# Seven more dummy matmuls at the front of the first layer of a four-layer kernel

**Profile.** How to read it: one execution, slowest core, us unless ns; L and a number is a source line. 1 busy time by engine, 2 the same in 40 slices (tenths; PEclk the granted TensorE clock), 3 DMA queues, 4 the chain that set the end, 5 groups by cost and what they waited for, 6 DMA issues and landing times. The chain is left out here.

```text
span 168.2 us, 3737 instructions; the slowest of 8 cores (165.2 to 168.2 us)
## 1 busy us (share of the span) xinstructions
PE 147.8 (88%) x1491; PEld 95.6 (57%) x1491; DVE 118.2 (70%) x250; ACT 81.6 (49%) x173; POOL 38.7 (23%) x52
## 2 busy tenths in 40 slices
PE   7669986899999997999998899999988999999640
PEld 7557563776675894633587486676786232234430
DVE  6759997469997468484679324533667999987654
ACT  3059999587666536532315553354007755360001
POOL 7637289325558000030000000000000000026000
PEclk9969999599999999999999999999999999999998
DMA  5799910000000000000000000000000103470001
GB/s 145 195 226 243 258 58 4 0 2 0 4 0 0 4 0 0 4 6 0 6 0 0 0 4 0 0 4 0 4 0 2 35 0 45 43 40 4 0 2 62
DMA packets 5770, 5.89 MB, mean 35 GB/s; under 512 B 1260, under 2 KB 5042, under 8 KB 5752
## 3 DMA queue, kind: packets, MB, share of 16 engines
q1 hardware_dynamic: 5752, 5.65, 16.5%
HBM read 4.73 MB, written 0.26 MB: 30 GB/s over the span
## 5 line engine op out<-in xcount | busy, mean ns | idle before, releaser
L655 PE MATMUL S<-RK,LQ 128*128 128x256 f32 x64 | 18.7, 415 | 1.7 <-DVE D L442 1.3
L368 POOL TENSOR_TENSOR E<-E,inv 128x512 f32<-128x512 f32 x15 | 15.6, 1041 | 15.8 <-DVE inv L452 15.7
L1207 POOL TENSOR_TENSOR sums<-sums,lifted 128x512 f32<-128x512 f32 x1 | 1.3, 1281 | 77.2 <-DVE lifted L1288 77.2
L918 PE MATMUL acc<-xs,w1s 96*32 96x256 f32 (+1 forms) x216 | 15.9, 451 | 0.3 <-DVE xs L807 0.3
L1046 ACT ACTIVATE z<-b2y,bias 128x138 f32<-128x138 f32 x32 | 9.4, 377 | 12.7 <-PE b2y L1083 12.6
L1010 DVE COPY g<-b2g 74x512 f32<-74x512 f32 x8 | 5.5, 687 | 14.1 <-PE b2g L1103 14.1
L655 PEld LDWEIGHTS S<-RK,LQ 128*128 128x128 f32 x64 | 11.2, 197 | 6.5 <-issue 3.7
L437 DVE TENSOR_REDUCE mx<-S 128x8 f32<-128x512 f32 x16 | 10.8, 678 | 4.5 <-PE S L658 4.3
L918 PEld LDWEIGHTS acc<-xs,w1s 96*32 96x32 f32 x216 | 6.9, 110 | 9.2 <-issue 5.4
L535 ACT ACTIVATE E<-D 128x512 f32<-128x512 f32 x16 | 10.0, 626 | 3.0 <-DVE D L442 2.9
L182 ACT ACTIVATE root<-mv,eps 128x1 f32<-128x1 f32 x4 | 1.2, 296 | 21.1 <-DVE mv L168 21.1
(11 more groups left out here) (222 smaller groups left out, 317.2 us busy)
## 6 DMA issues: line engine op xcount, KB each, us to landing
RK<-in_biasr SPq DMA_DIRECT2D x8, 256.0 KB, 6.3
xw<-in_xw SPq DMA_DIRECT2D x2, 256.0 KB, 2.8
x<-in_x SPq DMA_DIRECT2D x1, 512.0 KB, 8.9
spread_y<-head_tanh SPq DMA_DIRECT2D x1, 256.0 KB
own_mask<-head_sig SPq DMA_DIRECT2D x8, 32.0 KB, 3.4
out<-y SPq DMA_DIRECT2D x2, 128.0 KB, 1.8
w3p<-in_w3p SPq DMA_DIRECT2D x1, 192.0 KB
w3m<-in_w3m SPq DMA_DIRECT2D x1, 192.0 KB
```

The costliest lines, as they stand in the source:

```text
L368: nc.gpsimd.tensor_tensor(per_group(E[i % NW]), per_group(E[i % NW]), spread_out(inv[i % 2]), ALU.mult)\
L655: last = nc.tensor.matmul(bank, LQ[r][p][:, w, :, :].rearrange("p b q -> p (b q)"), RK[r][p][:, w, :], start=True, stop=mask is None)
L918: last = nc.tensor.matmul(acc[half][g][C * b:C * b + C, columns], wts[:, 3 * g + row, :], xs[:, b, rows.start + row:rows.stop + row, :].re ...
```

**Starting point.**

| what | value |
|---|---|
| time, median of 2 runs | 169.76 us (169.48 to 170.03) |
| time of the profiled execution | 169.96 us |
| its span on the slowest core, core 0 | 168.2 us |
| spans of the eight cores | 165.2 to 168.2 us |
| TensorE busy, share of the span | 147.8 us, 88% |
| VectorE busy | 118.2 us, 70% |
| ScalarE busy | 81.6 us, 49% |
| GpSimd busy | 38.7 us, 23% |
| core 0: the ten dummies of the front | from 1.11 us, for 4.63 us |
| core 0: projections start | 9.73 us, after 1.52 us of idle time, released by R |

**Task.**

```python
x = jnp.roll(x, (-SHIFT, -SHIFT), axis=(2, 3))
qkv = jnp.einsum('bchw,oc->bohw', x, qkv_w)
...
attn = jnp.einsum('wnqd,wnkd->wnqk', q, k) * SCALE
attn = attn + bias[None]
attn = attn.reshape(B, nW, NH, N, N) + mask[None, :, None]
attn = jax.nn.softmax(attn, axis=-1).reshape(B * nW, NH, N, N)
out = jnp.einsum('wnqk,wnkd->wnqd', attn, v)
...
out = jnp.einsum('bchw,oc->bohw', out, proj_w) + proj_b[None, :, None, None]
```

**Patch.** Three dummies are added to the ten ahead of the matmul that sums the statistics, two to the four behind it, and two new ones are issued behind the last projection and ahead of the first scores. These two write to S1, which the scores of the second window write after them.

```diff
@@ -599,11 +599,11 @@
         @block.tensor
         def _(pe):
             pe.wait_ge(s["warm_set"], 1)
-            keep_warm(nc, S[0], warm_in[:, :], 10)
+            keep_warm(nc, S[0], warm_in[:, :], 13)
             pe.wait_ge(s["channel_ready"], 1)
             pe.wait_ge(keep["placed_stats"], 1)
             norm.tensor(nc, A)
-            keep_warm(nc, S[0], warm_in[:, :], 4)
+            keep_warm(nc, S[0], warm_in[:, :], 6)
             pe.wait_ge(s["id_ready"], 1)
             pe.wait_ge(s["w_loaded"], 16)
 
@@ -700,6 +700,7 @@
                 pe.wait_ge(s["r_ready"], i + 1)
                 project(i, windows, wk, KEY_BANKS, s["k_done"])
                 project(i, windows, wq, QUERY_BANKS, s["q_done"])
+            keep_warm(nc, S[1], warm_in[:, :], 2)
             scores(0, 0, 0)
             scores(1, 0, 1)
             pe.wait_ge(s["v_loaded"], 16)
```

**Estimate beforehand.** Small steps on VectorE, ScalarE and GpSimd pace the front, where TensorE loses clock; the slowest core counts. Span 168.2 to 167.0 us, less 0.2 us given back: 169.76 - 1.0 = 168.8 us, range 167.4 to 170.1.

**After the run.** The kernel now needs 0.53% less time.

The kernel with seven more dummies takes 168.56 us (median of 20 runs, 167.69 to 169.22), against 169.43 us for the kernel before, timed again beside it (19 runs). The ratio is 0.9947, with a 95% interval of 0.993 to 0.9965: 0.9 us less, a gain that is clear of the noise and far inside 2%. Ratios, intervals and counts of core spans leave out the few slow runs, in which one die was over 1% longer at a lower granted clock, or the whole run over 1.5% longer than the fastest.

What follows compares the result with a forecast made beforehand.

Steps and rivals of the forecast that it cites:

- Gaps filled, full rate, scores near 12.6 us: Front of first layer: most cores keep full clock through the projections; scores up to 1.1 us earlier on core 0.
- No dummy on the path: Front waits of 1.12, 1.52 and 0.38 to 1.47 us: seven dummies at 0.28 us each fit at full clock.
- A second loss stays and names the slowest core: Near 28 us, untouched by the change: a core like core 4, ending at 167.0 us, becomes the new slowest.
- The sum: Whole span: 168.2 to 167.0 us, -1.2 us, less 0.2 us for cores that still drop; 169.76 - 1.0 = 168.8 us.
- The step that was off: Front: filling the gaps with all seven dummies keeps most cores' clock; core 0's granted 0.50 during projections marks the loss.
- The way to the other side: Front: dummies at low clock take twice as long, four to six delay real matmuls by 0.5 to 1 us; 170.6 us.

**Why the prediction was right, and where a step of it was off.**

**The main cause.** Before the change most cores ran the projections at half TensorE's rate: in the profile, the first one took 1.19 us on six of eight cores. With the change it took 0.67 us on all eight. A core at half the rate there ended some 0.6 to 1.5 us late, and one that lost its rate again near 30 us, which costs 1.6 us on its own, ended past 167.25 us. Before, 37 of 160 core spans were that long, after the change 3 of 168. The slowest of the eight cores fell from 167.8 to 166.8 us (medians). With only the three dummies ahead of the statistics the kernel took 168.51 us against 169.52 us beside it, which is all of the gain, and all eight cores of the profile kept the full rate. With only the two behind the statistics it took 168.64 us, nearly the same, though two cores of the profile still lost the rate. With only the two between projections and scores it took 169.67 us, which is no gain.

**Gaps filled, full rate, scores near 12.6 us.** The prediction expected core 0's scores to start 1.1 us earlier, at 12.6 us. They started at 12.61 us, and between 12.60 and 12.99 us on the eight cores. The number is right, but it took all of core 0's 1.1 us for clock, and that was in part luck. Three other cores with the low rate started their scores only 0.52 us late. Core 0's other 0.57 us came from a step of VectorE that took 0.73 us instead of 0.16 beside a copy on GpSimd. The change does not touch that: in the profile after it, core 6 had the same delay, and core 0 happened not to.

**No dummy on the path.** The prediction set 0.28 us for each against the waits they stand in. In the row behind the statistics it was 0.26 us at the full rate (1.57 us for six), and idle time was left behind this row and behind the two dummies ahead of the scores on every core of the profile. Right for these two places. The three dummies added ahead of the statistics cost more than the 0.84 us that the prediction counted, as much of that row runs before the rate has risen: ten dummies took 4.24 to 4.63 us on the eight cores, thirteen took 4.52 to 5.92 us. On two cores they ran right up to the statistics' matmul and made the scores 0.13 us late. At the low rate the last two can be on the path too: with only the two dummies ahead of the scores added, one core started its scores at 13.56 us instead of about 13.12.

**A second loss stays and names the slowest core.** The prediction took a core that keeps its rate at the front and loses it near 28 us as the new slowest, at 167.0 us. It was 166.8 us in the profile and in the median of 21 runs. Right, and shown by removal: five more dummies in the two gaps at 26 and 28 us, on top of the change, brought all cores of the profile to 165.1 to 165.3 us and the time to 167.11 us. Two losses that sit on different cores in different executions don't simply add. Filling the later gaps alone gave 168.40 us, the front alone 168.56, both 167.11 us: the ratios 0.9941 and 0.9947 multiply to 0.989, and together they measured 0.9856, as each alone leaves a slowest core that suffers the other.

**The sum.** 1.0 us less was forecast, 0.87 us was measured (169.43 to 168.56), and 168.56 against the predicted 168.8 us. Part of that nearness is chance. The forecast started from the 169.76 us of two runs, and more runs of the kernel before gave 169.43. It took the slowest core to fall from 168.2 us, and then gave back 0.2 us for which it named no row; the usual slowest core before ended at 167.8 us, so that the two inaccuracies nearly cancel (167.8 - 166.8 = 1.0 us).

**The step that was off.** The prediction credited all three groups with the kept clock, and read from the clock column which core had lost. Both were too coarse. One group is enough: the first alone gave 168.51 us, the second alone 168.64. And the column missed a form of the loss: before the change, core 3 had 1.00 there at the front, and yet its four dummies behind the statistics took 2.04 us instead of 1.12 and its first projection 1.19 us. Up to there it had never reached the full rate. Its ten dummies ended 4.63 us after they began, and it went idle before it sped up. Over all profiles with ten dummies in that row, 6 of 32 cores had not sped up by the end of the statistics' matmul, and with thirteen none of 24. So the three dummies seem also to do what the prediction didn't name: they keep TensorE busy until the rate has risen. With seven dummies instead of ten, six of eight cores had not reached it at 6.86 us (0.63 us and more for the statistics' matmul, against 0.39), and the kernel took 169.82 us against 169.41.

Nor does the length of the wait, which the prediction set out to fill, sort the cores. In the three profiles with ten dummies ahead of the statistics and four behind, 11 cores whose wait ahead of the statistics was 1.11 to 1.44 us lost the full rate by the projections, while 3 with 1.11 us and 4 with 1.51 to 1.68 us kept it (the other 6 had not reached it). After the change one core still waited 1.23 us and kept it. That the added dummies keep the rate is shown; by which of the two, the longer row or the shorter wait, is open.

The Trainium skill, page "TensorE: Matmul & The Clock Gate", section "What's actually happening", has it that "the default state is throttled, and activity releases the throttle". The trace agrees: the fourteen records of the seven dummies took 3.35 us from the start, 0.24 us each, where twelve at the full rate took 1.57 us, 0.13 us each, and the twenty-six records of thirteen dummies took 5.92 us at most, less than the 26 x 0.24 = 6.2 us of a row wholly at that pace. Section "Seeing it yourself" of the same page warns that the clock events of a trace can't be fully relied on; with the seven dummies, the column read 1.00 over 3.49 us of matmuls at half the rate.

**The way to the other side** (dummies at the low rate in front of real matmuls, 170.6 us) came up in part: with only the two dummies behind the statistics added, one core ran all six over 2.23 us and into the projections. It ended at 166.2 us, still less than a core that loses its rate near 30 us (166.8 us), so it did not set the time. Not settled: why, in that kernel, no core of 72 ended past 167.25 us, as a core with both losses does, where 37 of 160 of the kernel before passed 167.25 us.

**What to carry to other kernels.**

Judge TensorE's rate by the duration of one matmul form on every core, and look at its clock column only beside it. Where the slowest of several cores counts, list each loss that a core can suffer, with its price and how often it comes: curing the smaller one is worth only what it adds on cores that have both. Dummies belong into waits that another engine ends, and a first row of them should, as far as these runs show, last until the rate has risen on every core; those that stand behind the place where the rate is lost give nothing.

**What the runs showed of the hardware that had not been expected.**

- The granted clock reads 1.00 from the start of a trace, even where TensorE runs at half the rate: 2.04 us for four dummies on core 3 before, 1.12 us on the others.
- Waits far shorter than the low stretch they cause are enough. Two waits of 0.72 and 1.15 us, with some 1 us of work between them, cost a quarter of the cores their clock (on core 0 after the change from about 28.9 to 32.3 us), 1.6 us in the end. Five dummies, 1.55 us of work, in those waits stopped it on all of 32 core spans.
- Cores that run the same instructions at the same times, to 0.02 us, can part there: cores 0 and 3 of the kernel after did at 28.6 us. They had differed at the start alone, where their thirteen dummies took 5.01 and 5.37 us. What the difference hangs on no run here shows.
- A step of VectorE on 128x1 floats (`shift`) took 0.16 us on most cores. On 8 of the 64 cores profiled it took 0.19 to 0.75 us; on each of these a copy of 6x768 floats on GpSimd was running when it began, and it ended 0.01 to 0.02 us after the copy. Why, no run here shows.
